# A graph layer's prologue on 128 partitions, with s split between VectorE and TensorE, and r first in the last pass

**Trace summary.** One profiled execution on the slowest core, in us unless ns is written; L12 is line 12 of the kernel. 1 busy time (PEld: TensorE's weight loads), 2 busy tenths in 40 slices (PEclk: granted clock), 3 DMA queues, 4 the chain that ended last, 5 costly groups with the idle time before them and its releaser, 6 DMA issues.

```text
span 1127.9 us, 16787 instructions
## 1 busy us (share of the span) xinstructions
PE 876.3 (78%) x4809; PEld 702.7 (62%) x4809; DVE 799.7 (71%) x2543; ACT 482.3 (43%) x717; POOL 817.6 (72%) x886
## 2 busy tenths in 40 slices
PE   3604788888788888788788788888888878878787
PEld 3603676666676666676666676676666666766565
DVE  7764786776786776776777777677677677677584
ACT  4835443543443443443453353353353353354330
POOL 5557777777777777777777777777777777777771
PEclk8556899889889889889889988988998998989989
DMA  9885557557556556556656656656655755656641
GB/s 232 243 235 158 151 160 200 156 157 199 160 158 189 166 157 186 173 153 182 178 156 176 184 155 166 194 154 167 192 155 159 200 154 161 198 157 167 190 117 47
DMA packets 174645, 193.00 MB, mean 171 GB/s; under 512 B 124212, under 2 KB 139631, under 8 KB 174120
## 3 DMA queue, kind: packets, MB, share of 16 engines
q0 software_dynamic: 39888, 109.82, 35.4%
q1 hardware_dynamic: 133788, 82.58, 26.3%
q10 hardware_dynamic: 944, 0.30, 0.1%
HBM read 179.55 MB, written 13.09 MB: 171 GB/s over the span
## 4 chain that ended last, share of the span: by engine, by line
POOL 68%; issue 23%; PE 3%; DMA 2%; DVE 2%; SPq 1%; ACT 1%; POOLq 0%; ACTq 0%; DVEq 0%
POOL gathered_rows L903 68%; PE acc L945 2%; DMA x_all<-in_x 1%; DMA ae_bc<-in_A 1%; SPq L269 1%; PE z_ps L982 0%; DVE stats L551 0%; DMA node_table<-gathered_rows 0%; ACT gathered_rows L435 0%; SPq L250 0%; DVE low L536 0%; DMA gathered_rows<-node_table,index 0%; POOLq L61 0%; POOLq L900 0%; DVE junk L503 0%
## 5 line engine op out<-in xcount | busy, mean ns | idle before, releaser
L903 POOL DMA_INDIRECT gathered_rows<-node_table,index x831 | 787.7, 948 | 267.3 <-issue 253.0
L945 PE MATMUL acc<-gathered_rows,wts 128*128 128x257 f32 x2758 | 727.6, 421 | 131.8 <-DVE wts L1185 118.7
L945 PEld LDWEIGHTS acc<-gathered_rows,wts 128*128 128x128 f32 x2758 | 568.7, 212 | 245.5 <-DVE wts L1185 130.1
L1185 DVE TENSOR_SCALAR wts<-held_ps,rel,ex 128x128 f32<-128x128 f32 x1340 | 431.5, 399 | 13.8 <-ACT ex L1087 13.7
L1076 ACT ACTIVATE apart<-dst_bc,id_now 128x2176 bf16<-128x2176 int16 x147 | 184.2, 1315 | 11.7 <-DMA dst_wide<-in_dst 8.6
L1081 ACT ACTIVATE is_dst<-apart,one_col 128x2176 bf16<-128x2176 bf16 x147 | 184.2, 1315 | 2.1
L1087 ACT ACTIVATE ex<-below 128x17 f32<-128x17 f32 x50 | 10.9, 218 | 314.6 <-DVE below L1249 279.5
L1218 DVE TENSOR_TENSOR r<-gathered_rows,ee 128x17 f32<-128x17 f32 (+2 forms) x50 | 9.1, 183 | 174.9 <-DMA gathered_rows<-node_table,index 174.9
L1097 ACT ACTIVATE agg<-acc,den 128x256 f32<-128x256 f32 x48 | 22.8, 474 | 241.4 <-DVE den L1197 241.4
L1162 DVE TENSOR_REDUCE ee<-ef_a 128x17 f32<-128x1088 f32 x49 | 62.0, 1266 | 0.0
L1150 DVE TENSOR_TENSOR ef_a<-ef,held_ps 128x1088 f32<-128x1088 f32 x49 | 62.0, 1265 | 0.0
(11 more groups left out here) (124 smaller groups left out, 435.4 us busy)
## 6 DMA issues: line engine op xcount, KB each, us to landing
dst_bc<-dst_pad SPq DMA_DIRECT2D x49, 544.0 KB
ef<-in_edge_attr SPq DMA_DIRECT2D x48, 544.0 KB
gathered_rows<-node_table,index POOLq DMA_INDIRECT x831
x_now<-in_x SPq DMA_DIRECT2D x48, 128.0 KB, 5.0
out<-o SPq DMA_DIRECT2D x48, 128.0 KB
x_all<-in_x SPq DMA_DIRECT2D x10, 560.0 KB
node_table<-gathered_rows SPq DMA_DIRECT2D x4, 1128.8 KB
node_table<-gathered_rows SPq DMA_DIRECT2D x2, 564.4 KB
```

The source lines that it names most:

```text
L903: pool.indirect_dma_start(out=rows[:, s, j, :], **on_row(table, index[:, s, j:j + 1])).then_inc(done, 16)
L945: mm = nc.tensor.matmul(acc[:, w.c % 2, 0:F + 1], wts[:, n, :], rows[0:CH, chunk // G % UNROLL, chunk % G, 0:F + 1], start=(n == first), s ...
L1185: ins = nc.vector.tensor_scalar(wts[:, n, :], ids[:, at:at + WN], rel[:, h, b:b + 1], ex[:, h, b:b + 1], ALU.is_equal, ALU.mult)
```

**Starting point.**

| what | us |
|---|---|
| time, median of three runs (1126.38 to 1129.16) | 1127.35 |
| profiled execution: time, span | 1129.68, 1127.9 |
| GpSimd, 831 gathers: busy | 787.7 |
| GpSimd, idle before gathers | 267.3, of which 253.0 "issue" |
| TensorE busy, of it the weighted sums | 876.3, 727.6 |
| VectorE busy, ScalarE busy | 799.7, 482.3 |

**Computes.**

```python
def _L0_gnn_ref(h, e_feat, W, A, src, dst):
    z = h @ W.T                                   # N = 6250 nodes, 256 wide
    logits = z[src] @ A[0, :256] + z[dst] @ A[0, 256:512] + e_feat @ A[0, 512:]
    e = leaky_relu(logits, 0.2)                   # 106250 edges, sorted by dst
    ex = exp(e - segment_max(e, dst)[dst])
    alpha = ex / segment_sum(ex, dst)[dst]
    return segment_sum(alpha[:, None] * z[src], dst)

h = maximum(layernorm(x), 0.0)
out = x + _L0_gnn_ref(h, edge_attr, W, A, src, dst)
```

**Change tried.** The prologue holds x as 128 partitions of 48 rows, plus one column with the 106 rows that are left: 49 columns in five groups, the last one of nine. GpSimd makes no s; in the first four groups TensorE makes columns 0 to 3 and VectorE the other six. VectorE takes the statistics of a later group between the short steps that finish an earlier one, ScalarE's root of a group comes after part of the group before it, and the edge tests come ahead of the dots of group 2. The loads of W and A come from SyncE's queue, the lists of src and dst are read as contiguous rows and after x, and stores of the table no longer come behind a wait for the padding. TensorE turns dst's rows ahead of group 2 and src's ahead of the last group. At the end, r of the last pass is made and turned ahead of sums and divisors.

The core of the diff:

```diff
+    QN = 128
+    TALL = N // QN
+    TQ = TALL + 1
-    NP, ON_PE, ON_POOL = 2, 4, 3
-    ON_DVE = NT - ON_PE - ON_POOL
+    NP, ON_PE = 2, 4
+    ON_DVE = NT - ON_PE
-    src_rows = src[0:E - LAST_E].rearrange("(b c p) -> c b p", b=10, p=CH)
+    src_rows = src[0:E - LAST_E].rearrange("(c b p) -> c b p", b=10, p=CH)
...
# SyncE
                     load(0)
+                    sp.dma_start(w_sb[:], W.rearrange("(c p) i -> p c i", p=128)).then_inc(weights_in, 16)
+                    sp.dma_start(a_col[:], A[0, 0:2 * F].rearrange("(c p) -> p c", p=128), allow_slow_non_contiguous=True).then_inc(weights_in, 16)
...
-                    load(1)
-                    sp.wait_ge(weights_in, 48)
-                    load(2)
-                    for s, ends in ((0, src_rows), (1, dst_rows)):
+                    for k in range(1, NS):
+                        load(k)
+                    for s, ends in ((1, dst_rows), (0, src_rows)):
                         for p, n in ((0, RB_P), (RB_P, RB - RB_P)):
                             sp.dma_start(listed[p:p + n, s], ends[p:p + n]).then_inc(rows_in[s], 16)
-                    for k in range(3, NS):
-                        load(k)
...
+                    sp.wait_ge(line16_made, 1)
+                    sp.dma_start(line_of(dst16_pad[CH:CH + E]), line16[:]).then_inc(line16_out, 16)
                     sp.wait_ge(pads_made, 1)
...
-                    sp.wait_ge(pads_out, 32)
-                    sp.wait_ge(line16_made, 1)
-                    sp.dma_start(line_of(dst16_pad[CH:CH + E]), line16[:]).then_inc(line16_out, 16)
                     for k in range(NS - 1):
                         sp.wait_ge(s_kept, k + 1)
                         sp.wait_ge(dots_made, ON_DVE * (k + 1))
-                        sp.wait_ge(pool_dots, k + 1)
                         store(NT * k, NT * k + NT)
...
# GpSimd
-                    pool.wait_ge(uv_bc_kept, 1)
-                    dots(0)
+                    cast(1)
                     cast(0)
-                    dots(1)
-                    cast(1)
-                    for k in range(2, NS - 1):
-                        dots(k)
...
# TensorE
                     for k in range(NS):
                         if k == 2:
-                            turn_rows(0, 0, turned_rows[0])
-                        if k == 3:
                             pe.wait_ge(wt_kept, 1)
                             turn_rows(1, 0, turned_rows[1])
                             turn_rows(1, 1, turned_rows[2])
-                        if k == 4:
-                            pe.wait_ge(src_kept, 1)
-                            turn_rows(0, 1, turned_rows[0])
+                        if k == 3:
+                            turn_rows(0, 0, turned_rows[0])
+                            pe.wait_ge(rows_kept, 2)
+                            turn_rows(0, 1, turned_rows[1])
                         if k + 1 < NS:
                             one(Step(k))
...
# ScalarE
-                            if j == 7 and k.c == 0:
+                            if j == (7 if k.c < 2 else 5) and k.c + 1 < NS:
                                 root(k.plus(1))
...
-                        if k.c + 2 < NS:
-                            root(k.plus(2))
...
# VectorE
+                    def measure(k, j):
+
+                        if k >= NS or j >= in_group[k]:
+                            return
+                        if j % GRP == 0:
+                            dve.wait_ge(x_in[k][j // GRP], 48 if NT * k + j + GRP > TALL else 16)
+                        nc.vector.bn_stats(stats[:, k % 2, j, :], x_all[:, NT * k + j, :]).then_inc(stat_done, 1)
...
-                    spread(Step(0))
-                    roots(Step(0))
+                    for j in range(NT):
+                        measure(0, j)
+                    spread(0, NS)
+                    roots(0, NS)
+                    for j in range(NT):
+                        measure(1, j)
+                    spread(1, 2)
+                    roots(1, 2)
                     dve.wait_ge(uv_summed, 1)
                     nc.vector.tensor_copy(uv_col[:].rearrange("p f s -> p (f s)"), uv_ps).then_inc(uv_kept, 1)
-                    spread(Step(1))
+                    for j in range(ON_DVE):
+                        dot(0, j)
                     dve.wait_ge(wt_turned, 1)
                     nc.vector.tensor_copy(WT[:].rearrange("p a f -> p (a f)"), wt_ps[:]).then_inc(wt_kept, 1)
-                    roots(Step(1))
-                    for k in range(NS):
-                        if k + 2 < NS:
-                            spread(Step(k + 2))
-                        for j in range(NT if k + 1 == NS else ON_DVE):
-                            dot(k, j)
-                        if k + 2 == NS:
-                            edges()
-                        if k + 2 < NS:
-                            roots(Step(k + 2))
+                    spread(2, 3)
+                    roots(2, 3)
+                    for j in range(ON_DVE):
+                        dot(1, j)
+                    spread(3, 4)
+                    roots(3, 4)
+                    spread(4, NS)
+                    edges()
+                    for j in range(ON_DVE):
+                        dot(2, j)
+                    roots(4, NS)
+                    for j in range(ON_DVE):
+                        dot(3, j)
+                    for j in range(in_group[4]):
+                        dot(4, j)
...
# the windows: TensorE, last two steps
                     sums(w, 0)
                     sums(w, 1)
+                    sums(w, 2)
                     if not is_last(k):
-                        sums(w, 2)
+                        sums(w, 3)
                     wide(k, k.c % 2)
                     turn_agg(k.plus(-2))
                     outer(k.plus(-2))
                     turn_top(k)
                     if is_last(k):
-                        sums(w, 2)
-                    sums(w, 3)
+                        sums(w, 3)
...
                     w = k.plus(-1)
+                    wide(k, w.c % 2)
                     wait(pe, agg_made, k.times(1, -2))
                     sums(w, 0)
-                    wide(k, w.c % 2)
                     sums(w, 1)
...
# the windows: VectorE, r of the last part (sources) made at the end of the step before, and its
# divisors after the maxima
+                        if again:
+                            output(k.plus(-1))
+                            divisors(k)
...
+                    if is_last(k):
+                        sources(k.plus(1))
```

More of the change, by code:

```diff
@@ L75, in gnn_kernel @@
     NT, GRP = 10, 5
-    NS = TN // NT
-    NP, ON_PE, ON_POOL = 2, 4, 3
-    ON_DVE = NT - ON_PE - ON_POOL
+    QN = 128
+    TALL = N // QN
+    TQ = TALL + 1
+    REST = N - QN * TALL
+    REST_P = REST // 16 * 16
+    NS = -(-TQ // NT)
+    in_group = [min(NT, TQ - NT * k) for k in range(NS)]
+    assert NS == 5
+    NP, ON_PE = 2, 4
+    ON_DVE = NT - ON_PE
     FULL = 128
-    FRONT_P = 112
     assert ON_PE == 2 * NP
+    assert 0 < REST < QN and TALL - NT * (NS - 1) > GRP
+    TABLE_STORES = NS - 1 + 4
+    LINE_P = 112
     ST = F + 3
@@ L124, in gnn_kernel @@
         rows = sb("gathered_rows", [FULL, UNROLL, G, ROW], F32)
-        hs = rows[0:PN, 1:UNROLL].rearrange("p s g f -> p (s g) f")
-        assert (UNROLL - 1) * G >= TN
+        hs = rows[:, 1:UNROLL].rearrange("p s g f -> p (s g) f")
+        assert (UNROLL - 1) * G >= TQ and FULL == QN
         wide_set = sem("wide_set")
         table_out = sem("table_out")
-        late_d = [NT * k + j for k in range(NS) for j in range(NT) if k == NS - 1 or not ON_POOL <= j < ON_POOL + ON_PE]
+        late_d = [NT * k + j for k in range(NS) for j in range(in_group[k]) if k == NS - 1 or j >= ON_PE]
         with ExitStack() as ctx:
-            x_all = sb("x_all", [PN, TN, F], F32, ctx)
-            hT = sb("hT", [128, NP, 2, KF, PN], F32, ctx)
+            x_all = sb("x_all", [QN, TQ, F], F32, ctx)
+            hT = sb("hT", [128, NP, 2, KF, QN], F32, ctx)
             w_sb = sb("w_sb", [128, KF, F], F32, ctx)
             a_col = sb("a_col", [128, 2 * KF], F32, ctx)
-            a_rep = sb("a_rep", [128, 2 * KF, PN], F32, ctx)
-            ones = sb("ones", [128, PN], F32, ctx)
+            a_rep = sb("a_rep", [128, 2 * KF, QN], F32, ctx)
+            ones = sb("ones", [128, QN], F32, ctx)
             uv_col = sb("uv_col", [128, KF, 2], F32, ctx)
-            junk = sb("junk", [PN, 2, F], F32, ctx)
+            junk = sb("junk", [QN, 2, F], F32, ctx)
             warm = sb("warm", [128, 1], F32, ctx)
[L143 to L149, removed]
+            stats = sb("stats", [QN, 2, NT, 6], F32, ctx)
+            nt = {k: sb(f"nt_{k}", [QN, NT], F32, ctx)[:] for k in ("gap", "gap2", "ratio", "step")}
+            var = sb("var", [QN, NS, NT], F32, ctx)
+            std = sb("std", [QN, NS, NT], F32, ctx)
+            rstd = sb("rstd", [QN, NS, NT], F32, ctx)
+            shift = sb("shift", [QN, NS, NT], F32, ctx)
```

(154 more changed lines are left out.)

139 lines of the change are left out of this document (69 added, 70 removed).

**Effect.** The edit hardly moved the run time (-0.25%).

| | before | changed |
|---|---|---|
| time, median of 20 runs, us | 1127.96 | 1125.33 |
| ratio, with its 95% interval | | 0.9975 (0.9969 to 0.9981) |
| profiled execution: time, span (first to last instruction), us | 1129.68, 1127.9 | 1126.56, 1123.5 |
| time outside the span, us | 1.78 | 3.06 |
| first gather begins, us | 63.56 | 60.76 |

The account below looks back on a forecast made before the run. GpSimd's gathers were taken to bound the kernel: start of the first gather, a fixed run of gathers, and a tail. 1127.35 less 5 us (start) and 2.5 us (tail) gave 1119.8 us, range 1115.0 to 1124.5.

Parts of the forecast that it names:

- The end: Tail after the last gather: sums go into TensorE's idle 2.71 us and the last r goes first; 2.5 us saved.
- The prologue: Start up to the first gather: shift of group 4 near 47 us, last store lands near 57.5; 5 us saved.
- the earlier stores: Prologue: the first group's store, at 37.1 us behind the wait for the padding, could leave early; no separate size.
- ScalarE's freed wait: Prologue: 4.19 us of waiting for a later group's variance would leave ScalarE's queue.
- a gain of order: Prologue: edge tests moved ahead of the third group's dots, counted within the 5 us saved; no separate size.
- The strongest way that the forecast saw to a slower kernel: Prologue: TensorE's wait for dst's cast stalls ScalarE 6 us; prologue loses 3 us, no tail gain: 1130 us; slower 0.05.
- The other half of that fear: Prologue, same slower case: VectorE's edge tests hold the last shift longer; part of the 3 us loss, no separate chance.

**Why the prediction was wrong.**

The main cause of the outcome: the table's last store lands sooner, so that the first of 831 gathers, which then run without a wait worth naming, begins 2.8 to 3.9 us sooner (60.76 and 59.63 us in two profiles of the changed kernel, 63.56 before). That is the mechanism that was forecast, with a prologue 5 us shorter and 7.5 us in all; measured were 2.6 us. Two terms of the sum were mis-sized, and one was not seen.

- **The end, forecast 2.5 us, measured nothing clear of the scatter.** The step that failed: the forecast took TensorE's idle 2.71 us ahead of r (the part of the edge logits from sources and edge features, which TensorE turns), and the last r's place behind sums, as time to be won. Moving sums into that gap left TensorE waiting 2.10 us for VectorE's weights a little later, and everything TensorE does in the last steps has still to be done before the output: the last r was turned sooner, but the sums that had stood before it then stood behind it. With the end of before put back alone, the kernel took 1124.91 us and the changed kernel 1125.37. Between profiles the length of the end went with TensorE's granted clock some 30 to 40 us before the end, not with the order: from the start of the last gather to the last VectorE instruction it was 18.4 to 18.6 us in the two profiles at full clock (2.4 GHz) and 19.8 to 20.3 us in the seven with a stretch at half (1.2 GHz), with either order on both sides. In the profile of before TensorE had stood idle 2.71 us just ahead of the slow stretch, and in that of the changed kernel the stretch began within an idle time of 2.10 us; but the kernel with three columns given back to GpSimd had an idle time of 2.14 us there, and no slow stretch. What decides it stays open. The Trainium skill, "TensorE: Matmul & The Clock Gate", in its part on the gate, calls the warm-up at a kernel's start "run-variable". These traces agree: in two profiles of the changed kernel the clock of the first four slices of 28 us was 9, 9, 9, 9 and 8, 5, 5, 6 tenths.

- **The prologue, forecast 5 us, measured 2.8 to 3.9.** The step that failed reads: the shift of group 4 (which ScalarE needs to normalize its rows) comes near 47 us, the last store leaves near 53 and lands near 57.5. In two profiles ScalarE could start on that shift at 49.08 and 48.10 us, the two small stores at the end were issued from 54.60 to 57.11 and from 53.62 to 56.15 us, and the first gather came at 60.76 and 59.63. The 4.19 us that ScalarE had waited for a variance were gone, as forecast, but 4.08 us for TensorE's turns stood in their place: VectorE now copied the two vectors that TensorE multiplies by only after the statistics of two further groups, TensorE stood still for them (4.28 us), and W and the next group's rows were turned late. VectorE lost 2.58 us to that as well, and it was the engine that set the end, busy for 14.12 of the 14.5 us from 40 to 54.5, where its last dot was done. With that one copy moved ahead of the roots the first gather came 2.8 us sooner than in the changed kernel on the same chip (56.86 for 59.63), and the time fell from 1125.37 to 1123.19 us. This loss is shown, and it accounts for more than the whole shortfall of the term. A smaller part was lost behind the dots: the two small stores, issued one after the other in 2.5 us, were not counted, and from the start of the last dot to the first gather 6.8 to 7.0 us passed, 5.7 before.

- **Not seen: 1.2 us outside the span.** Between the span (first to last instruction) and the device time lay 1.7 to 1.9 us before and 2.7 to 3.3 us in the changed kernel. With 33 dots left out of VectorE's path for unsorted edges, which this data never enters, it was 1.7 to 1.9 us again. The sum was made on the span alone. The Trainium skill, "Runtime: NRT & Kernel Launch", under "Instruction fetch mechanics", says that each engine's instructions are streamed in blocks of 256, at a cost "mostly hidden". No run here shows a block, or that the 1.2 us are such a cost. They do depend on instructions that never run, and how much of them returns in the time stays open, as the time fell by only 0.4 us (0.8 in the mean).

What held: the earlier stores (27.96 for 37.09 us) and ScalarE's freed wait. The edge tests ahead of group 2's dots were counted as a gain of order, and no gain shows: while VectorE did them, from 40 to 46 us, the DMA engines stood at a share of 0.02. Putting the tests behind group 3's dots sent group 2's store at 43.66 instead of 47.20 us, yet the first gather gained only 0.3 us, as VectorE had the same work left. With the tests left out, and 4.1 us of that work with them, it began 2.7 us sooner. And the columns of s: with three of ten given back to GpSimd the spans stayed as they were (means of 1122.28 and 1122.47 us), though the first gather began 1.2 us sooner in the one profile.

The strongest way that the forecast saw to a slower kernel, TensorE waiting for the cast of dst, did not occur: the lists had been cast by 29.72 us, ahead of their use at 31.55. The other half of that fear, a last shift held by the edge tests, did in part: ScalarE waited 2.14 us for it, a wait that was gone with the tests behind group 3's dots.

**What to carry to other kernels.**

When a reorder takes a wait out of an engine's queue, follow what the engine waits for next: here a copy of 0.14 us, left behind a longer block of VectorE's work, put a wait of 4.08 us back through TensorE, where 4.19 had been taken out. An idle gap ahead of an instruction is only won if the end of the queue comes sooner by it; here sums that merely changed places left the end where it was. Compare two orders of the end at one level of the granted clock.

**What was not expected of the hardware.**

The time outside the span rose by about 1.2 us with a longer VectorE program and fell back when instructions that never run were taken out (1.72 to 1.77 us in the mean for before and three more kernels with a shorter program, 2.91 to 3.10 for five with the longer one). The two small stores of the rest column took 1.21 to 1.29 us each to issue in seven kernels, and 1.28 us together in the one where a large store had left sooner, while most large stores took 0.32 to 0.35 us each. With the same order of its instructions at the end, TensorE ran a stretch there at half clock in six profiles and at full clock in one; idle times of 2.1 us stood ahead of the sums in both cases.
